# An attention and gated feed-forward layer: the small transfers of the softmax denominators moved from GpSimd's to SyncE's DMA queue, with a new rehearsed order

**Trace summary.** One profiled execution on the slowest core, in us unless ns is written; L12 is line 12 of the kernel. 1 busy time (PEld: TensorE's weight loads), 2 busy tenths in 40 slices (PEclk: granted clock), 3 DMA queues, 4 the chain that ended last, 5 costly groups with the idle time before them and its releaser, 6 DMA issues.

```text
span 2295.4 us, 53738 instructions; the slowest of 8 cores (2274.3 to 2295.4 us)
## 1 busy us (share of the span) xinstructions
PE 2153.0 (94%) x20152; PEld 995.5 (43%) x20224; DVE 1040.8 (45%) x2185; ACT 1229.2 (54%) x1442; POOL 294.1 (13%) x452
## 2 busy tenths in 40 slices
PE   4999989989989999989999987989999999999998
PEld 3644434444433544434554433334444444444444
DVE  5875654454655554655555653421232212313122
ACT  5778868867777888768788876610111101111010
POOL 0021121122021121121120110100010100101000
PEclk9999999999999999999999999999999999999999
DMA  9433142223233233233121223166765757667563
GB/s 261 123 58 56 34 69 46 47 42 64 44 50 61 34 57 69 31 58 65 17 43 37 35 37 77 25 207 213 235 192 188 244 153 236 179 203 240 152 200 92
DMA packets 147290, 245.21 MB, mean 107 GB/s; under 512 B 48864, under 2 KB 72032, under 8 KB 144096
## 3 DMA queue, kind: packets, MB, share of 16 engines
q1 hardware_dynamic: 88704, 155.86, 22.7%
q0 software_dynamic: 58336, 85.91, 18.8%
HBM read 229.74 MB, written 50.59 MB: 122 GB/s over the span
## 4 chain that ended last, share of the span: by engine, by line
PE 77%; DMA 13%; issue 4%; DVE 4%; POOL 1%; ACT 1%; SPq 0%; DVEq 0%; POOLq 0%; ACTq 0%
PE FF L714 22%; PE CC L817 12%; PE SS L864 8%; PE SS L898 7%; PE FF L898 7%; PE SS L810 7%; DMA dns<-nrm 6%; DMA rcu<-rec_d 4%; PE FF L810 3%; PE CC L810 3%; PE SS L911 2%; PE CC L911 2%; DMA rec_d<-dns 2%; PE CC L714 1%; DMA lnx<-wsc 1%
## 5 line engine op out<-in xcount | busy, mean ns | idle before, releaser
L965 ACT ACTIVATE PR<-SS 128x1024 bf16<-128x1024 f32 (+1 forms) x1088 | 1014.5, 998 | 255.9 <-PE SS L864 250.3
L714 PE MATMUL FF<-xnT,lnx 64*128 64x512 bf16 x3072 | 412.8, 384 | 47.0 <-DVE lnx L1082 25.1
L864 PE MATMUL SS<-QK 64*128 64x512 bf16 (+3 forms) x2304 | 376.5, 364 | 4.3 <-ACT PR L965 1.4
L817 PE MATMUL CC<-PR,VT 128*32 128x512 bf16 (+3 forms) x4608 | 290.3, 366 | 0.0
L714 PEld LDWEIGHTS FF<-xnT,lnx 64*128 64x128 bf16 x3072 | 157.9, 95 | 213.6 <-issue 90.2
L714 PE MATMUL FF<-xnT,wqk 64*128 64x512 bf16 x1824 | 239.7, 378 | 7.3 <-DVE VT L1069 2.4
L1001 ACT ACTIVATE rsc<-FF 128x512 bf16<-128x512 f32 x32 | 17.4, 595 | 376.4 <-PE FF L898 350.9
L1082 DVE COPY lnx<-FF 128x512 f32<-128x512 f32 x192 | 123.5, 685 | 178.4 <-PE FF L714 178.2
L817 PE MATMUL CC<-PR,one 128*32 128x512 bf16 (+3 forms) x2304 | 174.2, 371 | 31.5 <-DVE nrm L1022 24.5
L864 PEld LDWEIGHTS SS<-QK 64*128 64x128 bf16 x2304 | 108.3, 94 | 219.9 <-issue 198.1
L898 PE MATMUL FF<-lnx,QK 128*128 128x512 bf16 x615 | 184.0, 379 | 2.2 <-DMA lnx<-wsc 1.6
(11 more groups left out here) (119 smaller groups left out, 2118.0 us busy)
## 6 DMA issues: line engine op xcount, KB each, us to landing
lnx<-wsc SPq DMA_DIRECT2D x314, 256.0 KB, 2.9
wqk<-wsc SPq DMA_DIRECT2D x70, 256.0 KB, 2.9
rcu<-rec_d POOLq DMA_DIRECT2D x64, 256.0 KB, 7.8
hid_d<-lnx SPq DMA_DIRECT2D x96, 128.0 KB, 2.8
wsc<-wf_l POOLq DMA_DIRECT2D x48, 256.0 KB, 8.0
QK<-hid_d SPq DMA_DIRECT2D x8, 1536.0 KB, 9.2
VT<-x POOLq DMA_DIRECT2D x22, 512.0 KB, 7.8
out<-VT POOLq DMA_DIRECT2D x40, 256.0 KB, 3.6
```

The costliest lines, as they stand in the source:

```text
L714: return pe.matmul(out, w[r], x[r], start=start, stop=stop, skip_group_check=True, tile_position=(64 * h, 0))
L817: return pe.matmul(out[32 * c:32 * c + 32], w, x, start=start, stop=False, skip_group_check=True, tile_position=(0, 32 * c))
L864: mm = pe.matmul(Sl[s % 2][:, h * 512 + off:h * 512 + off + w], Ks[g % 2][64 * h:64 * h + 64, j * 128:(j + 1) * 128], q[64 * h:64 * h + 64 ...
L965: act.activation(P3[s % NP][:, :, 0:w], Sl3[s % 2][:, :, 0:w], AF.Exp, scale=0.125).then_inc(s_exp, 1)
```

**Timings so far.**

| what | value |
|---|---|
| median of the timed runs | 2297.89 us |
| the profiled execution | 2297.31 us, span 2295.4 us on its slowest core |
| granted TensorE clock, mean, all cores | 0.986 to 0.989 |
| TensorE busy | 2153.0 us (94%) |
| VectorE / ScalarE / GpSimd busy | 45% / 54% / 13% |
| attention stage: VectorE waits for `dns<-nrm` | 98.3 us, 37 times |
| attention stage: VectorE waits for `rcu<-rec_d` | 70.5 us, 30 times |
| attention stage: TensorE waits for VectorE's copy out of CC (L1022) | 24.5 us, 7 times |
| attention stage: TensorE waits for VectorE's copies out of FF (L1082, L1088) | 23.9 + 18.5 us, 26 times |
| third stage (1500 to 2295 us): TensorE busy | 777.13 of 795 us |

**Reference program.**

```python
xn = _layernorm(x)
q, k, v = xn @ Wq.T + bq, xn @ Wk.T + bk, xn @ Wv.T + bv      # 16 heads of 64
q, k = _apply_rope(q), _apply_rope(k)
scores = where(causal, q @ k.T / sqrt(64), -inf)
attn = exp(scores - max) / (sum(exp(scores - max)) + EPS)
s = (attn @ v) @ Wo.T + bo
h = silu(xn @ wg.T) * (xn @ wu.T)                              # 3072 hidden
g = silu(h @ wd.T)                                             # wg, wu, wd = int weights / 127
return x + s * g
```

**Patch.** The two transfers `dns<-nrm` of a group, the store to `rec_d` and the broadcast read are issued by SyncE where they were issued by GpSimd; SyncE takes them in the order of its list `stored`, among the stores of the hidden tiles ("H") and contexts ("C"). GpSimd keeps the weight loads, the conversions and the load of `wo`. In the rehearsal a reciprocal job is held back 7000 ns where it was 5000, a normalize job 13000 ns where it was 10000, and there are four context scratches UA where there were three. The tiles of the exponentials (PR) go from 13 to 12. Since the rehearsal's numbers change, so does the order of all engines in the attention stage.

```diff
-NDELAY = 10000
-NP = 13
+DDELAY = 7000
+NDELAY = 13000
+NU = 4
+NP = 12
...
-                if ends and group_done[ends[0]] + to_dve <= now and norm_end.get(ends[0] - 3, 0 if ends[0] < 3 else never) <= now:
+                if ends and group_done[ends[0]] + to_dve <= now and norm_end.get(ends[0] - NU, 0 if ends[0] < NU else never) <= now:
...
-                        self.copied.setdefault(s + 1, []).append(("D", m))
+                        self.stored.setdefault(s + 1, []).append(("D", m))
...
-                            if w == "D" and max(cev_end[a], norm_end.get(a - 2, 0 if a < 2 else never)) + 5000 > now:
+                            if w == "D" and max(cev_end[a], norm_end.get(a - 2, 0 if a < 2 else never)) + DDELAY > now:
...
-                                self.copied.setdefault(s + 1, []).append(("R", a))
+                                self.stored.setdefault(s + 1, []).append(("R", a))
...
-        rcu = sb("rcu", [128, 1024], F32)
+        rcu = sb("rcu", [128, 1536], F32)
...
-        UA.append(rcu[:, 512:1024])
+        UA += [rcu[:, 512:1024], rcu[:, 1024:1536]]
...
-                def load_denominators(G):
-                    pool.wait_ge(s_cev, 2 * G + 2)
-                    ...
-                def load_reciprocals(G):
-                    pool.wait_ge(s_rec, G + 1)
-                    ...
+                def load_denominators(G):
+                    sp.wait_ge(s_cev, 2 * G + 2)
+                    if G >= 2:
+                        sp.wait_ge(s_rec, G - 1)
+                    for q in range(2):
+                        sp.dma_start(out=dd3[G % 2][:, q, :],
+                                       in_=UB[G % 2][64 * q:64 * q + 64:32, :].rearrange("h (b c) -> h b c", b=64, c=8)
+                                       ).then_inc(s_dl[G % 2], 16)
+
+                def load_reciprocals(G):
+                    sp.wait_ge(s_rec, G + 1)
+                    sp.dma_start(out=rec_d[G].rearrange("h (b c) -> (h b) c", b=64, c=8), in_=drec).then_inc(s_rst, 16)
+                    sp.wait_ge(s_rst, 16 * (G + 1))
+                    if G > 0:
+                        sp.wait_ge(s_cn, G)
+                    sp.dma_start(out=rcb, in_=rec_d[G].unsqueeze(1).broadcast_to([2, 64, 512])).then_inc(s_rb, 16)
...
+                        elif what == "D":
+                            load_denominators(k)
+                        elif what == "R":
+                            load_reciprocals(k)
...
-                        if G > 2:
-                            dve.wait_ge(s_cn, G - 2)
+                        if G > 3:
+                            dve.wait_ge(s_cn, G - 3)
...
-                    for k, u in ((0, UA[G % 3]), (1, UB[G % 2])):
+                    for k, u in ((0, UA[G % 4]), (1, UB[G % 2])):
...
-                    dve.tensor_mul(cb[G % 2], UA[G % 3], rcb).then_inc(s_cn, 1)
+                    dve.tensor_mul(cb[G % 2], UA[G % 4], rcb).then_inc(s_cn, 1)
```

More of the change, by code:

```diff
@@ L560, in _ @@
                     for what, G in plan.copied.get(s, []):
[L561 to L570, removed]
+                        while converted < NB:
+                            convert(converted)
+                            converted += 1
+                        pool.wait_ge(s_rope, NROPE)
+                        pool.dma_start(out=wo_s, in_=wo_l).then_inc(s_wo, 16)
                     for n in plan.loaded.get(s, []):
```

**Estimate beforehand.** TensorE was taken to set the attention stage's time, with 88.8 of 1385 us idle. From 2298 us, minus 11 (wo wait), minus 30 (other idle time), plus 6 (tile and stores) gave 2263 us, range 2246 to 2287 in 8 of 10 cases.

**Outcome.** The edit saved 3.1% of the run time.

The kernel after the change takes 2227.37 us (median of 4 runs, 2223.34 to 2229.22). The ratio to the kernel before is 0.9691, 95% interval 0.9673 to 0.9708: 71 us less, twice the 35 us forecast, and under the low end of the range. The profiled execution has a span of 2226.6 us on core 0, its slowest.

What follows compares the result with a forecast made beforehand.

Steps and rivals of the forecast that it cites:

- the clock: Attention stage, short groups at a pair's start: TensorE granted 0.96 of the clock; quoted, with no term in the sum.
- where the time was: Attention stage: of TensorE's 88.8 us idle, 12.7 of 57 us around short groups, 3.5 of 260 us between such places.
- The third stage: Stage after attention: claimed to stay as it is, with no term in the sum.
- VectorE's waits for the two transfers: Attention stage: nearly all of VectorE's waits at reciprocals and normalizes for these transfers should go.
- its price from the queue: Reciprocals' read: 256 KB lands in 2.9 us from SyncE's queue, against 7.8 us on GpSimd's.
- half of the idle time: Attention stage: of the other 59 us idle, 30 us go; the rest comes from the short groups themselves.
- the term for the load of wo: Attention stage: reciprocals' read behind wo on GpSimd's queue held TensorE 11.1 us; 11 us given back.
- the charge of 6 us for one tile less and for SyncE's stores: Attention stage: 6 us lost to one tile of exponentials less and stores on SyncE's queue behind the new waits.
- the way to a slower end: Outside short groups: late hidden stores and 12 tiles raise idle to 2.5%, 11 us more, 2309 us; slower, chance 0.09.

**Why the prediction had the sign and the place right, and the size and the cure wrong.**

The forecast was 2263 us (2246 to 2287), 35 us less than before; the kernel takes 2227.37 us, 71 us less. Of the 36 us between them, 20 are the clock, which had no term, and 17 are idle time, sized too small in all.

**The main cause.** VectorE works through a fixed order that the rehearsal wrote. The rehearsal believed that the denominators are spread 5 us after their copy and the reciprocals are back 10 us after the reciprocal; on the chip both often came later, so VectorE stood at these instructions for 98 and 70 us, the copies out of PSUM behind them came late, and TensorE stood. With 7 and 13 us in the rehearsal, the instructions that need the transfers stand later in VectorE's order and other work goes first. These two numbers alone, with the transfers left on GpSimd's queue, took the kernel before from 2298.05 to 2230.9 us (ratio 0.9711, 0.9695 to 0.9728), nearly all of the 71 us. With them in place, the move of the transfers to SyncE's queue took the ratio to 0.9702, which is within the intervals. The kernel before with its old order and no transfers at all took 2202.15 us, so the waits, and not the order of the matmuls as such, held the time.

**Right: where the time was.** The prediction said that TensorE's idle time lies around the short groups, with VectorE standing at a transfer. At five places where a new pair of heads begins with its short groups TensorE was idle for 49.8 us before and for 3.1 us after, on the same core and over the same groups. The third stage was said to stay: it took 784.4 us before and 785.3 us after. VectorE's waits for the two transfers, nearly all of which were to go, fell from 168.8 to 47.8 us.

**Wrong: what cures the waits.** The prediction named the move off GpSimd's queue first and the longer times of the rehearsal beside it, and it took its price from the queue: 2.9 us for the reciprocals' read on SyncE's queue, from another transfer of 256 KB there, that of the weights. On the chain of waits that sets the time, these reads took 7.1 to 12.8 us in the kernel with only the queue changed and 7.4 to 9.6 us after the whole change, against a median of 7.8 us on GpSimd's queue. The move alone gave 11 us (2287.06 against 2298.05 us). The size and the queue were the same as the weights'; the shape wasn't: the read is written as 2 rows, each broadcast to 64 partitions. While VectorE and TensorE stood and the read was all that was under way, the windows of the kernel before show how many DMA engines it used:

```profile
1422.00:1427.00 5.00, 0.00 (x0) 0.00 (x0) 0.00 (x0) 0.00 (x0) 0.00 (x0) 0.59 0.16 48
```

Their mean busy share is 0.16. The packet records of the same trace tell it exactly: the 256 KB are 64 packets of 4 KB, of 163 ns on average and 10.4 us together, and they lie within 5.2 us, so on average two are under way at a time. After the change, on SyncE's queue, it is two again (128 packets of 2 KB, 11.8 us together, within 5.7 us). The Trainium skill, page "DMA: Bandwidth & Descriptors", section "Rules for kernel authors", says that an outermost dimension of fewer than 16 confines a transfer to at most that many DMA engines. This transfer's outermost dimension is 2, and the trace agrees with its two packets at a time. That the shape makes the read slow is argued from this and not shown by a run: a reshaped read was not run.

**Wrong: half of the idle time was called inherent.** Of 59 us of idle time around the short groups the prediction took half, 30 us, as the rest would come from the short groups themselves. The change took away 46.7 us there, and with the old order and no transfers TensorE was idle for 22.7 of 1299.3 us of attention, 1.7%, about the rate of the long groups. The trace of the kernel before could have told: the stretch from 710 to 970 us, which the prediction quotes for the time between short groups, itself holds the start of a pair (the contexts of its first three groups are copied at 808.5, 816.3 and 827.6 us), and TensorE works through it:

```profile
805.00:870.00 65.00, 64.08 (x858) 32.54 (x856) 41.22 (x96) 52.35 (x60) 17.74 (x26) 1.00 0.36 59
```

(The idle time of the whole stage, 1385.00 - 1296.27, is 88.7 us, not 88.8, which changes nothing.)

**Wrong, and the largest single miss: the clock was left out.** The prediction quoted a granted clock of 0.96 around the short groups and gave it no term. TensorE's busy time in the attention stage fell from 1302.87 to 1282.84 us for the same work: 20.0 us, more than a quarter of the gain. Windows of the kernel before, at its longest stall (the columns are those of the other windows, the clock stands ahead of the last two numbers):

```profile
1405.00:1419.00 14.00, 13.73 (x156) 5.30 (x152) 4.14 (x8) 12.37 (x14) 0.56 (x1) 1.00 0.87 169
1419.00:1430.30 11.30, 0.20 (x2) 0.01 (x1) 1.89 (x3) 1.02 (x1) 0.82 (x1) 0.67 0.12 36
1430.30:1436.00 5.70, 5.68 (x50) 2.27 (x52) 1.39 (x2) 2.88 (x4) 0.00 (x0) 0.75 0.08 26
1436.00:1445.00 9.00, 8.97 (x110) 3.86 (x106) 4.73 (x10) 7.50 (x10) 0.40 (x1) 1.00 0.06 17
```

The clock is full (2.4 GHz) until TensorE stands, falls to the lower level (1.2 GHz) in the idle time, so that its mean is 0.67, and is still at the lower level for part of the work that follows, mean 0.75 over 5.7 us, before it is full again. Twelve matmuls of the same shape before and after the stall (start, us):

```profile
1412.40 1.46 PE L714 MATMUL FF<-xnT,lnx 64*128 64x512 bf16 x12
...
1430.32 2.74 PE L714 MATMUL FF<-xnT,lnx 64*128 64x512 bf16 x12 [11.11 <-DVE lnx L1082]
```

In the clock records of core 4 the lower level takes 54.6 us of the attention stage before the change, and TensorE works in 40.8 of them; after it, 6.8 and 4.5. As work takes about twice as long at half the clock, that is 20 us lost before and 2 after, an estimate that accounts for 18 of the 20.0 us. A stall can be paid twice, and the waits alone price only its first part. The Trainium skill, page "TensorE: Matmul & The Clock Gate", section "Part 1: The HAM clock gate", tells of the same two levels, the lower one when TensorE idles, and the trace agrees.

**Wrong: the term for the load of wo.** The prediction took back 11 us because the reciprocals would no longer queue behind this 2 MB load. In the group around it TensorE's idle time fell by 3.5 us, from 11.4 to 7.9. On the other queue the store of the reciprocals was held up all the same (the read behind it was issued 12.85 us after the store). With the load moved to the third stage the read followed its store after 1.5 us and the attention stage of the same core ended 7.1 us earlier, but the third stage took 10.1 us more, with the DMA engines fully busy. So a change of queue doesn't cure this wait: what the small store and the load share are the DMA engines, busy at 0.84 of their time while the store was under way.

**Wrong, and small: the charge of 6 us for one tile less and for SyncE's stores.** With three scratches and 13 tiles the kernel took 2228.3 to 2229.5 us, ratio 0.9702 (0.9679 to 0.9725), the same as the whole change. VectorE waited 6.3 us for hidden stores, the wait that the way to a slower end was built on; it stayed that small.

**Ledger of the same core, in us:**

| term | forecast | measured |
|---|---|---|
| idle time at the short groups | -30 | -46.7 |
| idle time at the load of wo | -11 | -3.5 |
| idle time in the rest of the attention stage | +6 | -1.8 |
| work of TensorE at a higher clock | 0 | -20.0 |
| third stage | 0 | +0.9 |
| sum | -35 | -71.1 |

Of the 41.1 us of idle time that remain after the change, 13.3 lie in the last 40 us of the attention stage, where TensorE waits for VectorE's copies out of FF (the kernel without transfers has 8.9 us in its last 25), 7.9 at the load of wo, and the rest is spread. What stays open: why the stalls came at five of the seven places where a new pair of heads begins and not at the other two, and how much of the 25 us between 2227 and the 2202 us of the kernel without transfers is waits and how much is the transfers' load on the DMA engines.

**What to carry to other kernels.**

Where streams are ordered by a rehearsal, its time for a transfer must cover what the trace shows, late cases too: 5 us more in two constants gave 66 us, and a different queue with the old constants 11, with the new ones nothing that could be told from the noise. Before you price a transfer from a row of another one, compare the shape as well as the size and the queue. Before you call idle time inherent, look for a place of the same kind that has none. And price a stall of TensorE as its idle time plus the work done at the lower clock behind it, here 52 and 20 us.

**What the runs showed of the hardware that was not expected.**

- The broadcast read of 256 KB, its outermost dimension 2, had two packets under way at a time on average. It took 7.1 to 12.8 us on SyncE's queue, where it was on the chain of waits, and a median of 7.8 us on GpSimd's, where 256 KB of weights took 2.9 us on SyncE's.
- A 2 MB load on GpSimd's queue held back 4 KB transfers on SyncE's: the spread of denominators took 12.94 us beside it, and the read of the reciprocals could be issued only 12.85 us after their store (1.5 us without the load).
- Of the 72 us by which the attention stage became shorter on one core, 20 us were the granted clock.
